# A target-attention kernel: PE's loop over all steps but the last, the probabilities normalised by ScalarE, a half turned in two pieces

**Profile.** How to read it: one execution, slowest core, us unless ns; L and a number is a source line. 1 busy time by engine, 2 the same in 40 slices (tenths; PEclk the granted TensorE clock), 3 DMA queues, 4 the chain that set the end, 5 groups by cost and what they waited for, 6 DMA issues and landing times.

```text
span 592.1 us, 41650 instructions
## 1 busy us (share of the span) xinstructions
PE 542.7 (92%) x18666; PEld 438.5 (74%) x18666; DVE 522.1 (88%) x577; ACT 263.3 (44%) x885; POOL 307.1 (52%) x1125
## 2 busy tenths in 40 slices
PE   5677799999999999999999999999999999999976
PEld 4465678787787877778787787877778787787755
DVE  4747689999999999999999999999999999999950
ACT  2223355445444554455445444553455345544523
POOL 6644445473745638364473745538364563836300
PEclk9879999999999999999999999999999999999999
DMA  8977699999999999999999999999999999999910
GB/s 329 412 272 245 240 403 401 403 397 408 396 402 404 406 394 397 399 404 399 402 402 404 397 392 413 403 395 392 408 399 403 401 404 398 397 405 405 396 73 7
DMA packets 47694, 219.17 MB, mean 370 GB/s; under 512 B 5696, under 2 KB 14416, under 8 KB 47648
## 3 DMA queue, kind: packets, MB, share of 16 engines
q1 hardware_dynamic: 46368, 217.35, 93.3%
q0 software_dynamic: 704, 1.05, 0.5%
q10 hardware_dynamic: 576, 0.25, 0.2%
HBM read 217.58 MB, written 1.05 MB: 369 GB/s over the span
## 4 chain that ended last, share of the span: by engine, by line
PE 72%; ACT 8%; DMA 8%; issue 6%; DVE 5%; SPq 0%; ACTq 0%; POOLq 0%; POOL 0%; DVEq 0%
PE ps_c L278 27%; PE ps_s L247 24%; PE ps_p L261 10%; ACT p_pad L385 8%; DMA hist<-r_history_sequence 7%; PE ps_y L288 4%; PE ps_u L235 3%; PE ps_u L295 3%; DVE blocks L447 3%; DMA w_in<-L_rec_W_o 1%; PE ps_p L337 1%; DVE probs_t L471 1%; DVE weights L467 1%; SPq L151 0%; DVE inv_sum L465 0%
## 5 line engine op out<-in xcount | busy, mean ns | idle before, releaser
L447 DVE STREAM_TRANSPOSE blocks<-hist 128x1536 f32<-128x1536 f32 (+1 forms) x256 | 457.6, 1818 | 13.0 <-DMA hist<-r_history_sequence 12.1
L196 POOL COPY u_pad<-u_sb 32x32 f32<-32x32 f32 x1024 | 234.4, 229 | 193.0 <-ACT u_sb L371 135.1
L278 PE MATMUL ps_c<-hist,p_pad 64*32 64x128 f32 x12800 | 203.2, 272 | 11.8 <-issue 11.0
L247 PE MATMUL ps_s<-blocks,u_pad 128*32 128x200 f32 x4096 | 194.0, 336 | 17.6 <-ACT p_pad L385 8.4
L278 PEld LDWEIGHTS ps_c<-hist,p_pad 64*32 64x32 f32 x12800 | 183.4, 106 | 34.5 <-issue 33.3
L385 ACT ACTIVATE p_pad<-ps_p,own 128x200 f32<-128x200 f32 x512 | 170.1, 443 | 44.3 <-PE ps_p L261 44.3
L247 PEld LDWEIGHTS ps_s<-blocks,u_pad 128*32 128x32 f32 x4096 | 123.6, 110 | 71.1 <-DVE blocks L447 21.2
L394 ACT COPY ctx_sb<-ps_c 128x128 f32<-128x128 f32 x128 | 27.8, 269 | 138.6 <-PE ps_c L278 138.6
L200 POOL TENSOR_SCALAR bias<-mask 128x200 f32<-128x200 int32 x64 | 56.5, 882 | 58.7 <-DVE neg_max L456 43.5
L376 ACT ACTIVATE probs<-neg_score,neg_max 128x200 f32<-128x200 f32 x64 | 29.6, 462 | 121.0 <-DVE neg_max L456 121.0
L261 PE MATMUL ps_p<-probs_t,place_sel 128*64 128x112 f32 x1024 | 64.7, 269 | 8.5 <-DVE probs_t L471 6.0
(11 more groups left out here) (37 smaller groups left out, 84.1 us busy)
## 6 DMA issues: line engine op xcount, KB each, us to landing
hist<-r_history_sequence SPq DMA_DIRECT2D x128, 832.0 KB, 8.5
hist<-r_history_sequence SPq DMA_DIRECT2D x128, 768.0 KB, 5.9
mask<-r_mask SPq DMA_DIRECT2D x64, 100.0 KB, 6.2
out<-out_sb POOLq DMA_DIRECT2D x21, 48.0 KB, 4.8
x_t<-r_target_item SPq DMA_DIRECT2D x1, 976.0 KB, 17.2
w_in<-L_rec_W_k ACTq DMA_DIRECT2D x1, 64.0 KB, 2.0
w_in<-L_rec_W_q SPq DMA_DIRECT2D x1, 64.0 KB, 2.3
w_in<-L_rec_W_v ACTq DMA_DIRECT2D x1, 64.0 KB, 6.7
```

Of the source, the lines that this page charges most:

```text
L196: pool.tensor_copy(to, source[Q * c:Q * c + Q, a]).then_inc(u_pad_ready, 1)
L247: mm = pe.matmul(ps_s[ring][Q * b:Q * b + Q, 0:S].rearrange("p (t j) -> p t j", j=J), u_pad[ring][:, i, b, c, :], blocks[slot][:, :, c, J ...
L278: mm = pe.matmul(ps_c[alpha][at:at + Q, 0:D], p_pad[rows, t + par, i, :], hist[2 * ring + i][rows, t + par, :], start=(t == 0), stop=(t + ...
L447: dve.transpose(blocks[g % BLOCKS][:, t0:t1].rearrange("p t c k -> p (t c k)"), hist[g % SLOTS][:, t0:t1, :].rearrange("p t d -> p (t d)") ...
```

**Starting point.**

- runs, median of 3: 593.98 us (592.8 to 595.83)
- profiled execution: 593.87 us
- its span, first to last instruction: 592.1 us
- PE, PEld, DVE busy: 542.7, 438.5, 522.1 us
- ACT, POOL busy: 263.3, 307.1 us
- from HBM: 217.58 MB, 369 GB/s over the span

**Reference program.**

```python
q = (target_item @ W_q).reshape(b, H, HD)
k = (history_sequence @ W_k).reshape(b, S, H, HD)
v = (history_sequence @ W_v).reshape(b, S, H, HD)
scores = jnp.einsum('bhd,bshd->bhs', q, k) / SCALE
scores = jnp.where(mask[:, None, :] == 0, NEG, scores)
attn = jax.nn.softmax(scores, axis=-1)
out = jnp.einsum('bhs,bshd->bhd', attn, v).reshape(b, A)
return out @ W_o
```

**Change tried.** PE's loop now runs all steps but the last: 21 turns of ring 0, 1 and 2 (steps 0 to 62). To make step 0 like the others, `ctx_sb` is cleared by POOL, which counts as a first copy of the context, and step 0 turns it like any other; the counts of `ctx_copied`, `ctx_t_done` move by one step. PE waits for the rest of the target ahead of the loop. In the ring 2 step both halves of the scores follow the place at once, and the wait for the expansion and the turn of the context stand behind them. `place` no longer waits for `expanded`. The idle products are replaced by small loops of transposes: 20 ahead of the first scores, 16 behind the wait for the target (12 in the tail as before). In the last step the two halves of the context follow each other, the round's outputs come behind them, and the last output of 32 rows has a PSUM buffer (ps_p) and an SBUF tile (`last_sb`) of its own.

ScalarE multiplies the probabilities with the reciprocal of their sum (`normalise`), behind the exponential. DVE's turn (1, 0) is made of two of 6 items (768 columns), with the reciprocal between them; the turn of the probabilities follows the second.

SP issues the mask of step p + 1 behind all four loads of step p.

```diff
-    LOOPS = (NP - 1) // RING - 1
-    IDLE = 51
-    WARM = 12
+    LOOPS = (NP - 1) // RING
+    IDLE = 0
+    WARM = (5, 4, 3)
...
                     if i == 1 and h == 0 and p == 0:
                         load_mask(0)
-                    if i == 1 and h == 0 and p + 1 < NP:
-                        load_mask(p + 1)
+                if p + 1 < NP:
+                    load_mask(p + 1)
...
+            pool.memset(ctx_sb[:, :, :], 0.0).then_inc(ctx_copied, 2)
...
             def scores(p, ring, i):
-                pe.wait_ge(turned, 4 * p + i + 3)
+                pe.wait_ge(turned, 5 * p + i + 4)
...
                 pe.wait_ge(probs_turned, q + 1)
-                wait(pe, expanded, q)
...
+            def warm(rounds):
+
+                with pe.Fori(0, rounds):
+                    for _ in range(4):
+                        pe.transpose(ps_y[:, 0:P], ident[:, :], ident[:, :])
+
+            def step(q, ring, r):
+
+                after = (ring + 1) % RING
                 place(q)
-                if not first:
-                    pe.wait_ge(ctx_copied, 2 * q)
+                if ring < 2:
+                    pe.wait_ge(ctx_copied, 2 * q + 2)
                     turn_context()
                     if ring == 0:
                         combine(r + 1)
                     if ring == 1:
                         outputs(q - 1)
-                scores(q + 1, (ring + 1) % RING, 0)
-                pe.wait_ge(expanded, q + 1)
-                scores(q + 1, (ring + 1) % RING, 1)
+                    scores(q + 1, after, 0)
+                    pe.wait_ge(expanded, q + 1)
+                    scores(q + 1, after, 1)
+                else:
+                    scores(q + 1, after, 0)
+                    scores(q + 1, after, 1)
+                    pe.wait_ge(expanded, q + 1)
+                    pe.wait_ge(ctx_copied, 2 * q + 2)
+                    turn_context()
                 context(ring, 0)
                 context(ring, 1)
-                if first:
-                    pe.wait_ge(rest_loaded, 16)
-                    pe.wait_ge(x_zero, 1)
-                    combine(1)
...
+            warm(WARM[0])
             scores(0, 0, 0)
             scores(0, 0, 1)
-            step(0, 0, 0, first=True)
+            pe.wait_ge(rest_loaded, 16)
+            warm(WARM[1])
             with pe.Fori(0, LOOPS) as r:
+                step(3 * r, 0, r)
                 step(3 * r + 1, 1, r)
                 step(3 * r + 2, 2, r)
-                step(3 * r + 3, 0, r + 1)
-            step(NP - 3, 1, NR - 2)
-            step(NP - 2, 2, NR - 2)
...
             pe.wait_ge(expanded, NP)
             context(0, 0)
+            context(0, 1)
             outputs(NP - 1)
-            context(0, 1)
-            pe.wait_ge(ctx_copied, 2 * NP)
+            pe.wait_ge(ctx_copied, 2 * NP + 2)
             turn_context()
-            outputs(NP)
+
+            pe.wait_ge(ctx_t_copied, NP + 1)
+            for h in range(H):
+                mm = pe.matmul(ps_p[0:Q, 0:D], ctx_t[:, h, 0:Q], w_vo[:, h, :], start=(h == 0), stop=(h == H - 1))
+            mm.then_inc(y_done, 1)
...
+            def normalise(p):
+                act.wait_ge(inv_ready, p + 1)
+                if p == 0:
+                    act.wait_ge(weights_zero, 1)
+                wait(act, probs_turned, p)
+                act.activation(weights[:, 0:S], probs[p % 2][:, :], ACT.Copy,
+                               scale=inv_sum[:, 0:1]).then_inc(weighted, 1)
...
             for q in range(NP):
                 exponent(q)
+                normalise(q)
                 if q >= 1:
                     finish(q - 1)
...
+            def reciprocal(p):
+                dve.wait_ge(exp_done, p + 1)
+                wait(dve, weighted, p)
+                dve.reciprocal(inv_sum[:, :], row_sum[p % 2][:, :]).then_inc(inv_ready, 1)
+
             def turn_probs(p):
-                dve.wait_ge(exp_done, p + 1)
...
-                dve.tensor_scalar(weights[:, 0:S], probs[p % 2][:, :], inv_sum[:, 0:1], None,
-                                  ALU.mult).then_inc(weighted, 1)
...
                 if p < NP:
-                    turn(p, 1, 0)
+                    turn(p, 1, 0, 0, 6)
+                if p >= 1:
+                    reciprocal(p - 1)
+                if p < NP:
+                    turn(p, 1, 0, 6, 12)
                 if p >= 1:
                     turn_probs(p - 1)
```

More of the change, by code:

```diff
@@ L34, in target_attention @@
     INV_SCALE = float(HD) ** -0.5
-    LOOPS = (NP - 1) // RING - 1
-    IDLE = 51
-    WARM = 12
-    assert D == P and GROUP * J == P and S == T * J and NP == RING * (LOOPS + 1) + 1
+    LOOPS = (NP - 1) // RING
+    IDLE = 0
+    WARM = (5, 4, 3)
+    assert D == P and GROUP * J == P and S == T * J and NP == RING * LOOPS + 1
     history_v = history.rearrange("b (j t) d -> (b j) t d", t=T)
@@ L222, in _ @@
                     pool.dma_start(out[r * ROUND:(r + 1) * ROUND, :], out_sb[:, :]).then_inc(out_stored, 16)
[L223 to L226, removed]
+            pool.wait_ge(y_copied, NR - 1)
+            pool.dma_start(out[(NR - 2) * ROUND:(NR - 1) * ROUND, :], out_sb[:, :]).then_inc(out_stored, 16)
+            pool.wait_ge(y_copied, NR)
+            pool.dma_start(out[(NR - 1) * ROUND:B, :], last_sb[:, :]).then_inc(out_stored, 16)
         @block.tensor
@@ L230, in combine @@
             def combine(r):
-                wait(pe, u_copied, r)
+                if not isinstance(r, int):
+                    pe.wait_ge(u_copied, r)
                 at = r * ROUND
@@ L334, in _ @@
             pe.wait_ge(sel_ready, 3)
+            pe.wait_ge(x_zero, 1)
             for _ in range(IDLE):
                 pe.matmul(ps_p[0:Q, 0:Q], ident[:, 0:Q], ident[:, 0:Q], start=True, stop=True)
+            warm(WARM[0])
             scores(0, 0, 0)
             scores(0, 0, 1)
-            step(0, 0, 0, first=True)
+            pe.wait_ge(rest_loaded, 16)
+            warm(WARM[1])
             with pe.Fori(0, LOOPS) as r:
+                step(3 * r, 0, r)
                 step(3 * r + 1, 1, r)
                 step(3 * r + 2, 2, r)
-                step(3 * r + 3, 0, r + 1)
-            step(NP - 3, 1, NR - 2)
-            step(NP - 2, 2, NR - 2)
             place(NP - 1)
-            pe.wait_ge(ctx_copied, 2 * (NP - 1))
+            pe.wait_ge(ctx_copied, 2 * NP)
             turn_context()
-            for _ in range(WARM):
+            pe.wait_ge(ctx_t_copied, NP - 1)
+            for _ in range(4 * WARM[2]):
                 pe.transpose(ps_s[1][:, 0:P], ident[:, :], ident[:, :])
@@ L391, in finish @@
                 act.wait_ge(ctx_done, 2 * p + 2)
-                wait(act, ctx_t_done, p)
+                act.wait_ge(ctx_t_done, p + 1)
                 for alpha in range(2):
@@ L430, in _ @@
                     store(r - 1)
-            store(NR - 2)
             finish(NP - 1)
             copy_context(NP - 1)
-            store(NR - 1)
+            store(NR - 2)
+            act.wait_ge(y_done, NR + 1)
+            act.copy(last_sb[:, :], ps_p[0:Q, 0:D]).then_inc(y_copied, 1)
         @block.vector
@@ L440, in _, with turn @@
                               AX.XY, ALU.add).then_inc(own_ready, 1)
-            def turn(p, i, half):
+            def turn(p, i, half, t0=None, t1=None):
                 g = 2 * p + i
-                t0, t1 = HALVES[half]
+                if t0 is None:
+                    t0, t1 = HALVES[half]
                 dve.wait_ge(hist_loaded[g % SLOTS][half], 16 * (g // SLOTS + 1))
@@ L458, in maximum @@
                                          accum_out=neg_max[:, 0:1]).then_inc(max_ready, 1)
+            def reciprocal(p):
+                dve.wait_ge(exp_done, p + 1)
+                wait(dve, weighted, p)
+                dve.reciprocal(inv_sum[:, :], row_sum[p % 2][:, :]).then_inc(inv_ready, 1)
             def turn_probs(p):
-                dve.wait_ge(exp_done, p + 1)
-                if p == 0:
-                    dve.wait_ge(weights_zero, 1)
-                wait(dve, probs_turned, p)
-                dve.reciprocal(inv_sum[:, :], row_sum[p % 2][:, :]).then_inc(inv_ready, 1)
-                dve.wait_ge(inv_ready, p + 1)
-                dve.tensor_scalar(weights[:, 0:S], probs[p % 2][:, :], inv_sum[:, 0:1], None,
-                                  ALU.mult).then_inc(weighted, 1)
                 dve.wait_ge(weighted, p + 1)
```

5 lines of the change are left out of this document (2 added, 3 removed).

**After the run.** The edit saved 2.5% of the run time.

The changed kernel takes 578.04 us (577.53 to 579.25) against 593.39 us (590.41 to 595.83) before, a ratio of 0.9754, 95% interval 0.972 to 0.9787. 587.0 had been forecast. The profiled execution takes 578.07 us, its span is 576.1, 16.0 less than before.

What follows compares the result with a forecast made beforehand. PE, DVE and DMA all run near their limit; DVE's chain sets the ring 2 step, PE the other two. Span 592.1 - 4.3 + 1.5 - 4.1 = 585.2, plus 1.8 around it: 587.0 us; own range 582 to 592, with rivals 577 to 594.5.

Steps and rivals of the forecast that it cites:

- the middle: The 57 steps from step 4's place to step 61's: a loop turn of 25.45 us against 25.37, +1.5 us.
- DVE's chain in the ring 2 step: DVE's work ahead of the probabilities' turn falls by 0.25 us a step; ring 2 step 8.04 instead of 8.42.
- The back edge: The ring 0 step now begins the loop's body and takes 3.21 us ahead of its place, not 3.11.
- The moved turn of the context: Between the ring 2 step's scores and the next context: 0.50 us on PE's path.
- That ScalarE's multiply costs nothing: In each step: 0.3 to 0.46 us long, done before DVE's second piece ends; cover 0.4 us.
- DMA: History loads in the middle: 0.3 us to spare, counted as nothing, bound up to 0.1 a turn (+2).
- The head: Up to step 4's place, three cold steps instead of four: 68.8 against 73.14, -4.3 us, bounds 0 and -7.
- The tail: From step 61's place: last turn of the context at 582.3, before 586.43, -4.1 us, bounds -2 and -5.
- 1: Rival, middle: DVE's 0.25 us comes through in every step, 14 less, about 571 us; chance 12%.
- 2: Rival, middle: ring 2 step stays at 8.42, +9 in place of +1.5, 594.5 us; chance 12%.
- 3: Rival, loop: body fetched again at its back edge, 2.2 us at some 20 jumps, +44, about 631; chance 10%.
- 4: Rival, head: brings nothing since target lands late, 591 us; within the forecast's range, 8 of its 66%.

Runs made afterwards that it cites:

- split_dve_mul: The changed kernel with the multiply back on DVE, behind the second piece of the turn: 584.87 us, ratio 0.9866.
- dve_only: The kernel before with only ScalarE's multiply, the two pieces and the reciprocal between them: 590.14 us, ratio 0.9972.
- noreorder: The changed kernel with the ring 2 step in the order of the other steps: 578.52 us, ratio 0.9773.
- unsplit: The changed kernel with DVE's turn (1, 0) whole again, ahead of the reciprocal, the multiply still on ScalarE: 592.46 us, ratio 0.9984.
- mask_back: The changed kernel with the next step's mask issued between the first and second halves of the loads again: 582.94 us, ratio 0.9855.
- turn_first: The changed kernel, in ring 2 the turn of the context ahead of the scores, the expansion awaited only before their last four products: 577.97 us, ratio 0.9765.
- D: The group of experiments on code met for the first time and code that doesn't stay, among them peel_last (585.95 us), peel_first (922.59 us) and peel_shift40 (590.94 us).
- target_early: The changed kernel with the rest of the target loaded behind step 0's history instead of step 1's: 579.75 us, ratio 0.9749.
- nowarm: The changed kernel without the 16 transposes behind the wait for the target: 578.64 us, ratio 0.9746.
- tail_old: The changed kernel with the last outputs in their old order and buffers: 580.35 us, ratio 0.9786.
- peel_last: The changed kernel with the loop's last turn, steps 60 to 62, written out behind it: 585.95 us, ratio 0.9863.
- peel_shift40: peel_first with 40 more PE instructions, of no other use, ahead of the loop: 590.94 us, ratio 0.9977.
- peel_first: The changed kernel with its first three steps written out ahead of the loop: 922.59 us, ratio 1.56.
- loop_only: The changed kernel with DVE's multiply and whole turn back and the ring 2 step in the others' order: 581.75 us, ratio 0.9832.
- tf_nomask: turn_first without the mask loads of steps 3 to 63, so its output is not the reference's: 573.65 us, ratio 0.9649.

**Why the prediction was wrong: the sign of the middle, and the sizes.**

-7 had been forecast, -15.4 was measured. That the kernel gets faster, in its head and in its tail, held. **The step that failed is the middle,** "8.04 + 9.02 + 8.39 = 25.45 against 25.37", +1.5 us: it measured 25.10 in the usual turn, 25.19 against 25.44 in the mean, -4.7 us. These are 6.2 of the 9.1 us that the span fell below the forecast; the tail has 1.6 and the head 1.3. By steps (medians of the middle) ring 2 takes 7.74 for the forecast 8.04, ring 0 9.01 for 9.02, ring 1 8.35 for 8.39. Point by point:

**DVE's chain in the ring 2 step (wrong size).** The term that failed is "first piece 0.90, reciprocal 0.15, second piece 0.91". It gave each instruction the distance that it has in before, where each waits for the one ahead of it. In the new order the reciprocal costs 0.05, and the two pieces together 0.06 more than the whole turn instead of 0.11: 1.81 instead of 1.96, and the probabilities are turned 0.40 earlier in a step instead of 0.25. split_dve_mul measures it apart. The other half of the 0.30 is behind it: the probabilities' turn takes 0.30 to the next start instead of 0.34, and the 4.16 to the second scores was read off wrongly. 288.85 is the end of ScalarE's expansion; DVE's turn had ended by about 288.6 (285.03 + 5.32 - 1.78).

**The back edge (wrong size, without effect).** "Takes the 3.21" was read off the one place behind the edge and carried over. After, it is 3.11. The forecast's price of 0.10 (3.21 against 3.11) was too low, since the late probabilities still held the 3.11: dve_only, with the old loop, has 3.21 across the edge and 3.03 elsewhere, that is 0.18. With the new loop it is 0.08. What in the old loop made it (the wait for `expanded` in the place, or where the body begins) wasn't taken apart.

**The moved turn of the context (right in kind).** 0.58 for the forecast 0.50, on PE's path. This and the cheaper back edge cancel, which is why the ring 0 step came out right: that is luck. noreorder shows that the moved order is worth nothing as a whole.

**That ScalarE's multiply costs nothing (right),** with a duration of 0.46, the upper bound. unsplit shows the price without the cover that was named: 14 us.

**The mask (not shown).** It was costed at nothing. The masks came later, as forecast: POOL's waits for them grew from 9.3 to 99.7 us between 100 and 500, and neither PE nor DVE waited for POOL in this stretch. mask_back doesn't show that the new place gains anything.

**DMA (right within its bound).** "I count nothing" was right for the usual turn, though of the 0.3 to spare nothing was left: DVE's waits for history between 100 and 500 grew from 1.5 to 12.2 us. The mean turn is 0.09 longer than the usual one, where the bound had 0.1. That the next step down ends there wasn't asked, and it is what turn_first ran into.

**The head (right in kind, 1.3 too small, within the scatter).** Cold code is the reason for the holes, by the packets (in D). The 16 transposes took 3.65 for the forecast 3.7. The target landed at 23.6 and not at 24.8, so step 0 was placed at 27.3 and not at 28.5; from there to step 4 it took 40.2 for the forecast 40.3. But this sum was PE's path with stalls of fixed size, and they were not of that size: the holes longer than 0.35 us are 4.9 in all, not 6.8, and others are too short to be told apart. target_early and nowarm show that the path isn't PE's alone: 5.1 and 3.4 us earlier at step 0 are gone at step 4. And one trace doesn't settle 1.3 us here: tail_old and peel_last, the same up to there, have step 4 at 68.32 and 71.11. peel_shift40 has it at 73.95, of which its cold step 3 makes 3.0.

**The tail (1.6 too small).** From place 61 to place 63 it took 16.7, before 20.6, forecast 17.7: the 0.8 for late history didn't come (DVE's turn of step 63's history at 551.93 waits for nothing). The last context had no hole (0.4), and the end behind the last turn of the context took 5.5 for 5.7. tail_old gives the order 1.1; the rest is cold code, 3.95 in steps 61 and 62 and some 0.7 in step 63, where peel_last shows as much.

**Rivals.** 1 fell with dve_only. 2 fell with the trace. 3 didn't happen here, but it is real: in peel_first its price is 345 us above the kernel after, not 44. 4 fell with the trace and with loop_only (step 4 at 67.5 and 68.3).

**What to carry to other kernels.**

Here, work handed to another engine paid only with something independent between the handing over and the return: cut a neighbour in two for that. When an engine's chain gets shorter, look which transfer becomes late next before the next edit. A loop of TensorE as long as this one (1755 instructions) should be checked for its code packets after each edit ahead of it, however small.

**What the hardware showed that I had not expected.**

- The loop of 1755 instructions is fetched anew in each turn or not at all, by 40 instructions ahead of it: 922.6 against 590.9 us, code packets 187 against 16, 6.7 us at the back edge.
- Cold code costs 1.8 to 2.7 us a step (30.4 and 33.1 for three steps instead of 25): PE stands until 1.2 to 1.6 us behind the end of the code's packet. The head absorbs what PE gains ahead of it.
- DVE's reciprocal takes 0.04 to 0.05 to the next start when the next instruction doesn't wait for it, 0.15 when it does.
- The DMA brings some 405 GB/s in the mean of this kernel's middle, at a busy share of 1.01 to 1.02, and has stretches of 25 us with 367 to 392 (tf_nomask) and with 415 (turn_first); the share alone didn't tell before (401 GB/s, 1.02) that there was 1% left.
